# Expert weights of a routed feed-forward layer converted early and parked in DRAM as fp16 pairs, the row buffer packed by tile, and routing split into six tiles and two

## The chip, the cores and the metric

The kernel runs on one core of one Trainium2 chip. The metric is the device time of one execution in microseconds (us). Before the change it is 481.09 us, the median of 3 runs (479.77 to 481.18).

## What is computed

The input is `x`, 4 sequences of 256 tokens with 256 channels. Two gated layers follow one another, each an attention over 64 context keys (16 heads of 16) and a feed-forward part, and each result is added to `x` with a `tanh` gate. The first feed-forward part quantises its rows and uses ternary weights (256 to 1024 to 256, with Silu, Gelu and a layer norm inside). The second attention quantises to int8. The last feed-forward part is the one that the change is about: a shared expert of width 704, and 16 small experts of width 176, of which each token uses 4:

```python
router_logits = x @ gate_w.T
routing_probs = jax.nn.softmax(router_logits.astype(jnp.float32), axis=-1)
topk_w, topk_idx = jax.lax.top_k(routing_probs, K)          # K = 4 of E = 16
topk_w = topk_w / topk_w.sum(axis=-1, keepdims=True)
shared = _silu_mul(x @ shared_gate_up.T, SI) @ shared_down.T
shared = shared * jax.nn.sigmoid(x @ shared_gate_vec.T)
def step(acc, ew):
    w_gu, w_d, cw = ew
    h = _silu_mul(x @ w_gu.T, I)
    return (acc + h @ w_d.T * cw[:, None], None)
```

## The kernel before

**Tiles and stages.** The 1024 tokens are 8 tiles of 128 rows, two tiles (one "batch" b) per sequence. All engines walk one written list, `ORDER`, of stages such as `f_act:2` (Silu and Gelu of batch 2) and each engine runs its share of every stage in that order. An engine never overtakes: an instruction that waits holds up everything behind it on its engine. Stages of several batches are interleaved. The names used below: `h_*`, `q0`, `max0`, `exp0`, `pv0`, `o0`, `go`, `x1` are the first attention; `f_rows`, `f_tr`, `f_up`, `f_act`, `f_stats`, `f_norm`, `f2_rows`, `f2_int`, `f2_tr`, `down`, `x2` the ternary feed-forward part; `x_*`, `q1`, `max1`, `exp1`, `pv1`, `o1`, `p_*`, `wp`, `x3` the second attention; `r_*`, `router`, `lg`, `xhl` prepare the last part.

**GpSimd's small factors.** GpSimd computes the norm factors of each batch (`norm_factor`, L564; `inner_factor`, L579; `rms_factor`, L588) and, in `biased` (L616), the sum of a row and its bias. `inner_factor(b)` gives first the negative mean that ScalarE's squares of `f_stats:b` need as bias, then waits for these squares. `rms_factor(b)` waits for the squares of `f_norm:b`.

**Expert weights.** The matmuls of the experts take each weight as a sum of two fp16 numbers. From t = 32 us SyncE's queue first gathers the 16 experts in DRAM (`wx`, fp32, 86 transfers, L454 to L463), then fills the row buffer `xs` with padding rows (17 transfers), and only then loads the first expert (`load_expert`, L490). Stages `we:0` to `we:9` convert the first ten: ScalarE writes the high half and scales the raw copy (L757, L760), GpSimd subtracts (L628). The last six are converted while the shared expert is computed: ScalarE the high half, VectorE the low one (`low_expert`, L1234 to L1238). Two raw buffers are in use at a time, so the load of expert e waits for the low half of expert e-2.

**Shared expert.** After `ORDER` TensorE computes 12 half-steps n = 0 to 11 (`gate_or_up`, `shared_down`); ScalarE does Silu and the high half of the product, VectorE product and low half. Its fp16 weights are converted on the way.

**Routing.** VectorE and ScalarE do softmax and top-4 of all 8 tiles after `ORDER` (`route_logits`, `route_exp`, `route_top`, `route_weights`). TensorE counts ranks after half-step 1 (`ranks`, L1616). VectorE makes the row numbers in `route_index` (L1288), which stands between the product and the low half of half-step 0. Expert e owns 1024 rows of `xs`, so a table `rti` of first rows per tile is needed (`tile_starts`, `tile_rows`, L1317) and read by SyncE register by register (L531).

**Scatter, expert loop, output.** GpSimd then issues 32 indirect DMAs of 128 rows (L663) into `xs`. When all have landed SyncE loads the 47 tiles of `xs` one by one, TensorE transposes and multiplies them with the expert's weights, and GpSimd adds the rows to one of three accumulators in DRAM (L670). At the end 12 transfers bring the accumulators back, VectorE adds, and 4 transfers write the result.

Of the kernel before, what the change touches and what calls it, by code (L numbers as in the profile page):

```python
# [29 lines left out]
P = 128  # L30
# [26 lines left out]
MAGIC = 12582912.0  # L57
NEG = 1.0e30
# [6 lines left out]
C_BASE = C_TB + NT  # L65
C_END = C_BASE + E
# [5 lines left out]
def selections():  # L72
# [21 lines left out]
def flamingo_kernel(nc, x, ctxT, mask_col, mask_row, gates, proj0, proj1, rows, cols, w1, w2, router, experts,  # L94
                    const32, neg_sel, ident16, spread, out):
    es = ExitStack()
    with es:
# [17 lines left out]
        KH = [part(early, 0, 2048, F16), part(late, 0, 2048, F16)]  # L115
        KL = [part(early, 2048, 2048, F16), part(late, 2048, 2048, F16)]
# [26 lines left out]
        ones_col = part(late, 0, P)  # L143
# [117 lines left out]
        wx = nc.dram_tensor("wx", (E, P, EB), F32, kind="Internal").ap()  # L261
# [7 lines left out]
        def bank_f16(k):  # L269
# [8 lines left out]
        ld_xs = [sem(f"ld_xs{s}") for s in range(NXR)]  # L278
# [48 lines left out]
        def tiles(b):  # L327
# [10 lines left out]
            ternary q0:1 qb0:1 h_stats:2 max_tr0:0 exp0:0 max0:1 pv0:0 h_stats:3 max_tr0:1 o0:0 exp0:1  # L338
            h_rows:2 o_tr:0 pv0:1 weights1 o0:1 go:0 h_tr:2 x1:0 keys1 q0:2 o_tr:1 qb0:2 go:1 h_rows:3
            f_rows:0 h_tr:3 f_tr:0 x1:1 values1 f_up:0 f_act:0 max0:2 f_rows:1 q0:3 qb0:3 max_tr0:2 exp0:2  # L340
            f_tr:1 max0:3 f_up:1 f_stats:0 f_act:1 f_norm:0 pv0:2 f_stats:1 max_tr0:3 f2_rows:0 o0:2 o_tr:2
            exp0:3 f2_int:0 f2_tr:0 pv0:3 f_norm:1 o0:3 go:2 f2_rows:1 x1:2 f2_int:1 f_rows:2 o_tr:3 go:3
            f_tr:2 x1:3 f_up:2 f_rows:3 down:0 we:0 f_act:2 x2:0 f2_tr:1 x_rows:0 f_tr:3 f_up:3 f_stats:2 f_act:3
            down:1 f_norm:2 x2:1 x_tr:0 x_rows:1 we:1 q1:0 x_tr:1 qb1:0 f_stats:3 max1:0 f2_rows:2 q1:1 f2_int:2
            qb1:1 max_tr1:0 f2_tr:2 exp1:0 down:2 we:2 f_norm:3 x2:2 f2_rows:3 x_rows:2 pv1:0 max1:1 x_tr:2 o1:0
            max_tr1:1 p_rows:0 f2_int:3 q1:2 we:3 f2_tr:3 qb1:2 max1:2 down:3 max_tr1:2 exp1:1 p_tr:0 x2:3 wp:0
            x_rows:3 x_tr:3 we:4 x3:0 we:5 pv1:1 o1:1 q1:3 p_rows:1 p_tr:1 we:6 qb1:3 max1:3 max_tr1:3 rinit
            r_rows:0 wp:1 r_tr:0 exp1:2 x3:1 we:7 r_lo:0 r_rows:1 router:0 r_tr:1 we:8 xhl:0 lg:0 pv1:2 o1:2 exp1:3
            router:1 r_lo:1 lg:1 p_rows:2 pv1:3 we:9 p_tr:2 xhl:1 o1:3 p_rows:3 wp:2 p_tr:3 x3:2 r_rows:2 wp:3 r_tr:2
            x3:3 r_lo:2 router:2 lg:2 r_rows:3 shared_w r_tr:3 router:3 xhl:2 lg:3 r_lo:3 xhl:3"""  # L350
# [53 lines left out]
        def pieces(f, n):  # L404

            done = 0
            while done < n:
# [28 lines left out]
        def weights_of(e, low):  # L436
            return we[:, e * WE + low * EB:e * WE + (low + 1) * EB]
# [5 lines left out]
        def _(sp):  # L443
# [28 lines left out]
            for a in range(NACC):  # L472
                load(acc[a].rearrange("(t p) d -> p t d", p=P), zero_row.unsqueeze(1).broadcast_to([P, T + 1, D]), st_init)
            load(wx[:, HB:P, EB - D:EB].rearrange("e p d -> p e d"), zero_row[0:P - HB].unsqueeze(1).broadcast_to([P - HB, E, D]), wx_ready)
            for e in range(E):
                gu = wx[e, :, 0:KC * 2 * EI].rearrange("p (q f) -> p q f", q=KC * 2)
                for c, lo, hi, at in pieces(e * EI, EI):
                    load(gu[:, :, at:at + hi - lo],
                         experts[c, :, 0:KC * 2 * P].rearrange("p (q f) -> p q f", q=KC * 2)[:, :, lo:hi], wx_ready)
                for c, lo, hi, at in pieces(e * EI, P):  # L480
                    load(wx[e, at:at + hi - lo, EB - 2 * D:EB - D], experts[c, lo:hi, KC * 2 * P:WC], wx_ready)
                for c, lo, hi, at in pieces(e * EI + P, EI - P):
                    load(wx[e, 2 * at:2 * (at + hi - lo), EB - D:EB].rearrange("(f r) d -> f r d", r=2),
                         experts[c, lo:hi, KC * 2 * P:WC].unsqueeze(1).broadcast_to([hi - lo, 2, D]), wx_ready)
            for e in range(E):
                load(xs[e * REG:(e + 1) * REG, :].rearrange("(t p) n -> p t n", p=P),
                     pad_row.bitcast(I32).unsqueeze(1).broadcast_to([P, T, ROW // 2]), st_init)
            load(xs[E * REG:XROWS, :], pad_row.bitcast(I32), st_init)

            def load_expert(e):  # L490

                if e >= 2:
                    sp.wait_ge(*low_of(e - 2))
                load(raw_of(e), wx[e], ld_we[e % 2])
# [9 lines left out]
            for e in range(4):  # L504
                load_expert(e)
# [6 lines left out]
            for e in range(4, 10):  # L512
                load_expert(e)
# [420 lines left out]
        def _(dve):  # L934
# [493 lines left out]
            for n in range(NSH):  # L1428
# [10 lines left out]
                elif n == 5:  # L1439
                    tile_masks()  # L1440
# [479 lines left out]
```

## Time and profile before

| | |
|---|---|
| median of 3 runs | 481.09 us |
| the profiled execution | 481.74 us |
| its span, first to last instruction | 479.9 us |
| TensorE / VectorE / ScalarE / GpSimd busy | 352.8 / 307.3 / 244.3 / 206.5 us |
| granted TensorE clock, mean | 0.838 of full speed |
| DMA | 75.98 MB, mean 158 GB/s |
| span of SyncE's first 86 / next 17 transfers | 62.06 / 47.90 us |

"Busy" counts the time in which an engine executes; the rest it waits. The span lacks the 1.84 us that the execution has around it. All times in the rows further down are us from the start of the span. In rows by instruction, the bracket says how long the engine had been idle and what it had waited for; `x2` means two instructions merged into one row.

### The profile page before, as it was taken

To read this page: it belongs to the slowest core of one execution; us is meant where nothing else is said; L and a number is where in the kernel's file an instruction comes from. 1 tells how busy PE (TensorE), PEld (TensorE's weight loads), DVE (VectorE), ACT (ScalarE), POOL (GpSimd) and SP (SyncE) were. 2 spreads that over 40 slices of the span, in tenths; PEclk is the share of its full clock that TensorE was granted. 3 is DMA by queue.
4 is the path that set the end of the run, shared out by engine and by line. 5 is a ranking of instruction groups with operands and counts; after the bars stand their busy time and mean duration, and the time that the engine had idled before them with its cause. 6 is when DMAs were issued, how large, how long until landed. Compare 5 with 4: busy or idle time off the path is not lost.

```text
span 479.9 us, 8214 instructions
## 1 busy us (share of the span) xinstructions
PE 352.8 (74%) x2268; PEld 242.7 (51%) x2268; DVE 307.3 (64%) x900; ACT 244.3 (51%) x465; POOL 206.5 (43%) x245
## 2 busy tenths in 40 slices
PE   0848997675863446957798868999479999999900
PEld 0536784454742124735567754556356666666500
DVE  2698569497684497987862666886525454555406
ACT  1203343798614985736646552445246666666500
POOL 2732148101053242215444321887507767776730
PEclk9987799976886587859857857999869999999955
DMA  6997676699995101003221420565247878887568
GB/s 204 418 387 196 152 185 157 167 375 372 370 372 185 53 1 53 1 1 105 82 73 53 131 74 12 174 207 213 100 124 124 136 124 138 124 135 102 60 118 276
DMA packets 70523, 75.98 MB, mean 158 GB/s; under 512 B 19792, under 2 KB 65360, under 8 KB 69968
## 3 DMA queue, kind: packets, MB, share of 16 engines
q1 hardware_dynamic: 62176, 64.57, 43.4%
q0 software_dynamic: 8304, 10.88, 14.0%
q8 instruction: 21, 0.34, 0.3%
q14 instruction: 22, 0.18, 0.1%
HBM read 40.42 MB, written 44.45 MB: 177 GB/s over the span
## 4 chain that ended last, share of the span: by engine, by line
SPq 30%; PE 23%; issue 13%; DVE 11%; POOL 10%; ACT 6%; DMA 6%; POOLq 1%; ACTq 0%; DVEq 0%
SPq L447 29%; POOL xs L663 6%; PE ps L1604 3%; DMA early<-wx 2%; POOL acc L670 2%; PE ps L1827 2%; PE ps L1815 2%; DMA acc<-qhl,mid 2%; ACT late L912 1%; PE ps L1817 1%; PE ps L1816 1%; DVE late L1471 1%; PE ps L1844 1%; DMA xhl<-acc 1%; PE ps L1613 1%
## 5 line engine op out<-in xcount | busy, mean ns | idle before, releaser
L670 POOL DMA_INDIRECT acc<-qhl,mid x47 | 72.7, 1547 | 43.5 <-ACT qhl L920 18.9
L663 POOL DMA_INDIRECT xs<-early,mid x32 | 37.8, 1183 | 26.3 <-issue 26.3
L920 ACT ACTIVATE qhl<-ps,wT 128x256 f32<-128x256 f32 x47 | 22.3, 474 | 33.6 <-PE ps L1848 28.8
L1471 DVE TENSOR_TENSOR late<-hT,late 128x176 f16<-128x176 f32 x47 | 16.8, 357 | 31.6 <-ACT late L912 31.6
L898 ACT ACTIVATE late<-ps 128x512 f16<-128x512 f16 x47 | 27.1, 576 | 10.5 <-PE ps L1798 10.5
L1815 PE MATMUL ps<-early,late 128*128 x94 | 30.2, 321 | 0.1
L1816 PE MATMUL ps<-early,late 128*128 x94 | 30.1, 321 | 0.0
L1817 PE MATMUL ps<-early,late 128*128 x94 | 30.1, 320 | 0.0
L1478 DVE COPY late<-ps 128x384 f16<-128x384 f16 x47 | 16.8, 357 | 15.9 <-PE ps L1829 15.9
L1088 DVE TENSOR_REDUCE mx<-ps 128x8 bf16<-128x512 f32 x32 | 20.6, 684 | 8.8 <-PE ps L1564 8.6
L628 POOL TENSOR_TENSOR early<-mid,early 128x1216 f16<-128x1216 f32 x6 | 15.1, 2509 | 24.3 <-ACT mid L760 24.3
L568 POOL TENSOR_SCALAR ve<-mv 128x2 f32<-128x2 f32 x16 | 4.7, 292 | 47.7 <-DVE mv L958 47.5
L628 POOL TENSOR_TENSOR early<-early 128x1216 f16<-128x1216 f32 x4 | 10.0, 2490 | 34.2 <-ACT early L760 34.2
L1798 PE MATMUL ps<-idh,early 128*128 128x128 f16 x188 | 19.0, 225 | 7.5 <-DMA early<-xs 7.5
L1458 DVE SCALAR_TENSOR_TENSOR hT<-ps,hT 128x176 f32<-128x176 f32 x47 | 15.5, 331 | 10.2 <-ACT hT L905 10.2
L1590 PE MATMUL ps<-mT,negs 128*128 128x256 bf16 x64 | 21.2, 331 | 0.0
L876 ACT ACTIVATE qhl<-oo 128x512 f16<-128x512 f32 x12 | 7.6, 630 | 24.7 <-DVE oo L1413 24.7
L1741 PE MATMUL ps<-xhl,PT 128*128 128x512 f16 x48 | 19.2, 400 | 0.7 <-ACT xhl L682 0.7
L1798 PEld LDWEIGHTS ps<-idh,early 128*128 128x128 f16 x188 | 14.8, 100 | 9.3 <-issue 7.2
L1742 PE MATMUL ps<-xhl,PT 128*128 128x512 f16 x48 | 19.0, 396 | 0.0
L912 ACT ACTIVATE late<-hT 128x176 f16<-128x176 f32 x47 | 18.3, 390 | 1.2 <-DVE hT L1458 1.2
L1743 PE MATMUL ps<-xhl,PT 128*128 128x512 f16 x48 | 18.7, 390 | 0.0
(296 smaller groups left out, 1151.2 us busy)
## 6 DMA issues: line engine op xcount, KB each, us to landing
xs<-xhl SPq DMA_DIRECT2D x16, 1152.0 KB, 12.0
mid<-wx SPq DMA_DIRECT2D x12, 608.0 KB, 4.0
early<-xs SPq DMA_DIRECT2D x47, 144.0 KB
acc<-xhl SPq DMA_DIRECT2D x3, 1152.0 KB, 18.5
early<-wx SPq DMA_DIRECT2D x4, 608.0 KB, 6.2
PT<-experts SPq DMA_DIRECT2D x6, 384.0 KB, 4.4
early<-w SPq DMA_DIRECT2D x2, 1024.0 KB, 11.3
wx<-experts SPq DMA_DIRECT2D x8, 256.0 KB, 3.4
```

The source lines that it names most:

```text
L447: sp.dma_start(dst, src).then_inc(s, 16)
L628: gp.tensor_tensor(weights_of(e, 1), raw_of(e), weights_of(e, 0), ALU.subtract).then_inc(we_lo, 1)
L663: gp.indirect_dma_start(xs, bass.IndirectOffsetOnAxis(idx[:, t, k:k + 1], 0), XRi[:, t, :], None, bounds_check=XROWS - 1).then_inc(scat_do ...
L670: gp.indirect_dma_start(acc[i % NACC], bass.IndirectOffsetOnAxis(tok[:, i:i + 1], 0), oev[:, i % 4, :], None, bounds_check=(T + 1) * P - 1 ...
L898: nc.scalar.activation(xT[:, i % 3, :], bank_f16(2 + i % 2)[:, 0:2 * D], ACT.Copy).then_inc(xt_evac, 1)
L912: nc.scalar.activation(h16r[:, i % 3, :, 0], th32[:, i % 3, :], ACT.Copy).then_inc(hh_done, 1)
L920: nc.scalar.activation(oev[:, i % 4, :], ps[:, 6 + i % 2, 0:D], ACT.Copy, scale=cwt[:, i:i + 1]).then_inc(out_evac, 1)
L1471: v.tensor_tensor(h16r[:, i % 3, :, 1], th32[:, i % 3, :], h16r[:, i % 3, :, 0], ALU.subtract).then_inc(hl_done, 1)
L1798: ins = tr(bank_f16(2 + i % 2)[:, j * P:(j + 1) * P], XR[:, i % NXR, j * P:(j + 1) * P], idh[:, :])
L1815: mm(o, x(0, k), w(0, k), start=k == 0, stop=False)
L1816: mm(o, x(1, k), w(0, k), start=False, stop=False)
L1817: ins = mm(o, x(0, k), w(1, k), start=False, stop=k == KC - 1)
```

## The change

- SyncE gathers only the 48-row tails of the down weights in DRAM (`wt`). Each expert is then loaded straight from the input into one of two raw buffers (`load_raw`), converted into one of two output buffers, and the finished pair is stored to `wx`, now fp16 (`store_expert`). Later the pairs are loaded to their place in SBUF in three groups (`load_experts`): 0 to 5, 6 to 8, 9 to 15. The raw and output buffers lie in `late` and in `xhl_raw`.
- Stages `ehi:e` and `elo:e` replace `we:e`. For the experts in `BY_ACT` (0 to 4 and 9 to 11) ScalarE writes high half and scaled copy and GpSimd subtracts. For the other eight (5 to 8 and 12 to 15) GpSimd does all three passes. Their places in `ORDER` run from just after `exp0:0` to just before `r_tr:0`. No expert is converted in the shared part any more.
- The first two chunks of the shared weights are converted in stages `shi`, `slo` (ScalarE and GpSimd) instead of `shared_w` (ScalarE and VectorE).
- `xs` is packed: tile i lies at rows 128 i onwards, 6,016 rows in place of 16,512. SyncE loads two tiles with one transfer at a fixed address; `tile_rows` and `rti` are gone. `xs` is filled in 6 parts between the experts' loads.
- Softmax and top-4 run for tiles 0 to 5 (`rz:0`, `rt:0`) inside `ORDER` and for tiles 6 and 7 at its end. TensorE transposes the last batch's routed rows and counts ranks after the gate and up products of half-step 0. `route_index` first makes the tile starts, then the row numbers.
- Token number T p + t instead of 128 t + p goes with each row, so that the last reads of the accumulators find 2 KB in a row.

```diff
-            load(wx ...)  86 transfers, fp32, all experts, then 17 transfers into xs
+            load(wt[:, HB:P, :] ... zero_row ...)
+            for e in range(E):
+                for c, lo, hi, at in pieces(e * EI + P, EI - P):
+                    load(wt[e, ...], experts[c, lo:hi, KC * 2 * P:WC] ..., wt_ready)
+            def load_raw(e):
+                if e >= 2:
+                    sp.wait_ge(we_lo, e - 1)
+                dst = eraw[e % 2]
...
+                load(dst[:, EB - D:EB], wt[e], ld_we[e % 2])
+            def store_expert(e):
+                sp.wait_ge(we_lo, e + 1)
+                load(wx[e], eout[e % 2], st_we[e % 2])
...
+            load_raw(0)
+            load_raw(1)
+            for a in range(NACC):
+                load(acc[a] ... zero_row ...)
+            for e in range(2, E):
+                store_expert(e - 2)
+                load_raw(e)
+                if 2 <= e < 2 + len(xs_parts):
+                    init_rows(*xs_parts[e - 2])
+                if e == 12:
+                    sp.wait_ge(lt_psum, 4 * B)
+                    sp.wait_ge(av_psum, T)
+                    sp.wait_ge(go_psum, T)
+                    load_experts(0, 6)
...
             sp.wait_ge(scat_done, 16 * T * TOP)
-            for i in range(NT):
-                at = sp.value_load(rti[0:1, i:i + 1], min_val=0, max_val=E * REG)
...
-                load(XRi[:, i % NXR, :], xs[bass.ds(at, P), :], ld_xs[i % NXR])
+            for j in range(0, NT, 2):
...
+                load(XRi[:, j % NXR:j % NXR + n, :], xs[j * P:(j + n) * P, :] ..., row_load(j)[0])
...
             def low_expert(e):                      # GpSimd
+                hi, lo = out_of(e, 0), out_of(e, 1)
+                if e in BY_ACT:
+                    gp.wait_ge(*scaled_by_act(e))
+                else:
+                    gp.wait_ge(*loaded(e))
+                    if e >= 2:
+                        gp.wait_ge(*stored(e - 2))
+                    link(gp.tensor_scalar(hi, eraw[e % 2], WS, 0.0, ALU.mult, ALU.add))
+                    link(gp.tensor_scalar(eraw[e % 2], eraw[e % 2], WS, 0.0, ALU.mult, ALU.add))
+                gp.tensor_tensor(lo, eraw[e % 2], hi, ALU.subtract).then_inc(we_lo, 1)
...
             def high_expert(e):                     # ScalarE
                 act.wait_ge(*loaded(e))
+                if e >= 2:
+                    act.wait_ge(*stored(e - 2))
...
             def route_index():                      # VectorE
+                dve.wait_ge(count_psum, 1)
+                step(v.tensor_scalar(tcv, ps[:, 6, 0:E], 63.5, 1.0 / P, ALU.add, ALU.mult))
+                step(v.tensor_scalar(tcv, tcv, MAGIC, None, ALU.add))
+                step(v.tensor_scalar(scan[:, 0, E:2 * E], tcv, -MAGIC, None, ALU.add))
+                for j, d in enumerate((1, 2, 4, 8)):
+                    step(v.tensor_tensor(scan[:, (j + 1) % 2, E:2 * E], ..., ALU.add))
                 dve.wait_ge(rank_psum, 1)
...
```

The part of the new order in which the argument moves (stages that hold no `ehi` or `elo` stand as before):

```
... f_up:1 f_stats:0 ehi:4 f_act:1 elo:4 f_norm:0 elo:5 pv0:2 f_stats:1 max_tr0:3 f2_rows:0 o0:2 o_tr:2
elo:6 exp0:3 f2_int:0 f2_tr:0 pv0:3 f_norm:1 elo:7 o0:3 go:2 f2_rows:1 x1:2 f2_int:1 ehi:9 f_rows:2 o_tr:3 go:3
f_tr:2 x1:3 f_up:2 f_rows:3 down:0 elo:8 f_act:2 x2:0 ...
```

## Rows read from the trace of the kernel before

**Rows 1.** Page, part 4: shares of the chain that ended last, by engine.
```profile
SPq 30%; PE 23%; issue 13%; DVE 11%; POOL 10%; ACT 6%; DMA 6%; POOLq 1%; ACTq 0%; DVEq 0%
```
**Rows 2.** Timeline of SyncE's queue: start, length, instruction, transfers.
```profile
32.04 62.06 SPq L447 DMA_DIRECT2D wx<-experts  x86
94.14 47.90 SPq L447 DMA_DIRECT2D xs<-xhl  x17
```
**Rows 3.** Timeline of ScalarE around the first expert, and of VectorE before it.
```profile
143.33 1.41 DVE L1153 SCALAR_TENSOR_TENSOR early<-ps,dq,early 128x512 f32<-128x512 f32 x2 [0.19 <-PE ps L1613]
...
150.83 1.22 ACT L757 ACTIVATE early<-early 128x1216 f16<-128x1216 f32 x1 [11.87 <-DMA early<-wx]
...
158.98 1.04 ACT L836 ACTIVATE early<-early 128x1024 f32<-128x1024 f32 x1
```
**Rows 4.** Chain of waits in order of time, 195 to 255 us: start, length.
```profile
198.61 1.11 ACT early L757
199.75 1.23 ACT early L760
201.05 2.50 POOL early L628
...
218.44 2.48 POOL early L628
...
251.59 1.11 ACT early L757
```
**Rows 5.** Groups by line: GpSimd's passes. Busy us, mean ns.
```profile
L628 POOL TENSOR_TENSOR early<-early 128x1216 f16<-128x1216 f32 x4 | 10.0, 2490 | 34.2 <-ACT early L760 34.2
L600 POOL TENSOR_SCALAR early<-mid,c 128x512 f16<-128x512 f32 x8 | 5.4, 692 | 0.1
L610 POOL TENSOR_SCALAR early<-mid,vm 128x128 f32<-128x128 f32 x8 | 2.9, 369 | 0.0
```
**Rows 6.** Timelines of GpSimd and ScalarE, 108 to 132 us.
```profile
109.91 1.15 ACT L733 ACTIVATE mid<-early,fsum 128x1024 bf16<-128x1024 f32 x1 [1.25 <-POOL fsum L583]
...
124.67 0.69 POOL L593 TENSOR_TENSOR zz<-zz,eh 128x2 f32<-128x2 f32 x1
131.80 0.64 ACT L682 ACTIVATE oT<-ps 128x256 f32<-128x256 f32 x2
```
**Rows 7.** Stretches: length, then busy us of PE, PEld, DVE, ACT, POOL, then clock and DMA.
```profile
100.00:120.00 20.00, 13.78 (x87) 10.80 (x86) 16.89 (x26) 17.47 (x26) 2.09 (x6) 0.66 1.09 373
120.00:140.00 20.00, 16.54 (x83) 13.26 (x80) 14.03 (x43) 9.21 (x17) 4.50 (x9) 0.83 1.09 371
```
**Rows 8.** Page, part 6: one kind of gather transfer, count, KB, us to landing.
```profile
wx<-experts SPq DMA_DIRECT2D x8, 256.0 KB, 3.4
```
**Rows 9.** Timeline of VectorE: the same instruction beside GpSimd's L628, and alone.
```profile
201.36 2.61 DVE L1122 TENSOR_SCALAR cen<-X,mv 128x256 f32<-128x256 f32 x2
...
223.85 0.62 DVE L1122 TENSOR_SCALAR cen<-X,mv 128x256 f32<-128x256 f32 x2
```
**Rows 10.** Timelines of VectorE and GpSimd in the scatter.
```profile
311.89 1.42 DVE L1237 SCALAR_TENSOR_TENSOR early<-mid,early 128x1216 f16<-128x1216 f32 x1
...
312.12 2.04 POOL L663 DMA_INDIRECT xs<-early,mid  x1 [0.30 <-issue]
314.46 0.97 POOL L663 DMA_INDIRECT xs<-early,mid  x1 [0.30 <-issue]
```
**Rows 11.** Timelines: VectorE's row numbers, TensorE's last product of the shared expert.
```profile
296.55 0.18 DVE L1298 TENSOR_SCALAR mid<-m 128x32 int32<-128x32 f32 x1
...
342.52 0.27 PE L1757 MATMUL ps<-PT,qhl 128*128 128x256 f16 x1
```
**Rows 12.** Chain of waits in order of time: end of the scatter, and of the output.
```profile
344.10 2.44 DMA xs<-early,mid
...
348.66 2.17 DMA early<-xs
...
469.46 5.84 DMA xhl<-acc
```

More of the change, by code:

```diff
@@ L142, in flamingo_kernel @@
         ones = sb("ones", [P, P], BF16)
-        ones_col = part(late, 0, P)
+        ones_col = part(late, 3 * EB, P)
         vm = sb("vm", [P, 2, B, 2])
@@ L342, in flamingo_kernel @@
[L342 to L350, printed above, removed]
+            ternary q0:1 qb0:1 h_stats:2 max_tr0:0 exp0:0 ehi:0 max0:1 pv0:0 h_stats:3 max_tr0:1 elo:0 o0:0 exp0:1
@@ new lines, in flamingo_kernel @@
+            h_rows:2 o_tr:0 pv0:1 ehi:1 elo:1 weights1 o0:1 go:0 h_tr:2 x1:0 keys1 q0:2 o_tr:1 qb0:2 go:1 h_rows:3
+            f_rows:0 h_tr:3 f_tr:0 ehi:2 x1:1 values1 ehi:3 elo:2 f_up:0 f_act:0 elo:3 max0:2 f_rows:1 q0:3 qb0:3 max_tr0:2 exp0:2
+            f_tr:1 max0:3 f_up:1 f_stats:0 ehi:4 f_act:1 elo:4 f_norm:0 elo:5 pv0:2 f_stats:1 max_tr0:3 f2_rows:0 o0:2 o_tr:2
+            elo:6 exp0:3 f2_int:0 f2_tr:0 pv0:3 f_norm:1 elo:7 o0:3 go:2 f2_rows:1 x1:2 f2_int:1 ehi:9 f_rows:2 o_tr:3 go:3
@@ new lines, in flamingo_kernel @@
+            f_tr:2 x1:3 f_up:2 f_rows:3 down:0 elo:8 f_act:2 x2:0 f2_tr:1 x_rows:0 f_tr:3 f_up:3 f_stats:2 f_act:3
+            down:1 f_norm:2 elo:9 x2:1 x_tr:0 ehi:10 x_rows:1 q1:0 x_tr:1 qb1:0 f_stats:3 elo:10 max1:0 f2_rows:2 q1:1 f2_int:2
+            qb1:1 max_tr1:0 f2_tr:2 exp1:0 down:2 f_norm:3 ehi:11 x2:2 elo:11 f2_rows:3 x_rows:2 pv1:0 max1:1 x_tr:2 o1:0
+            max_tr1:1 p_rows:0 elo:12 f2_int:3 q1:2 f2_tr:3 qb1:2 max1:2 down:3 elo:13 max_tr1:2 exp1:1 p_tr:0 x2:3 wp:0
+            x_rows:3 x_tr:3 x3:0 elo:14 pv1:1 o1:1 q1:3 p_rows:1 p_tr:1 qb1:3 max1:3 max_tr1:3 rinit r_rows:0 wp:1 elo:15 r_tr:0
@@ L351, in flamingo_kernel @@
+            exp1:2 x3:1 r_lo:0 r_rows:1 router:0 r_tr:1 xhl:0 lg:0 pv1:2 shi:0 slo:0 o1:2 exp1:3 router:1 r_lo:1 lg:1
+            p_rows:2 pv1:3 p_tr:2 xhl:1 shi:1 slo:1 o1:3 p_rows:3 wp:2 p_tr:3 x3:2 r_rows:2 wp:3 r_tr:2 x3:3 r_lo:2 router:2
+            lg:2 rz:0 r_rows:3 rt:0 r_tr:3 router:3 xhl:2 lg:3 rz:1 r_lo:3 xhl:3 rt:1"""
         order = [(w.split(":")[0], int(w.split(":")[1]) if ":" in w else None) for w in ORDER.split()]
@@ L488, in _ @@
[L488 to L494, printed above, removed]
+                    load(dst[at:at + hi - lo, EB - 2 * D:EB - D], experts[c, lo:hi, KC * 2 * P:WC], ld_we[e % 2])
+                if e == 0:
+                    sp.wait_ge(wt_ready, 16 * (sum(tails) + 1))
+                load(dst[:, EB - D:EB], wt[e], ld_we[e % 2])
@@ L496, in load_shared, with load_experts @@
+            def store_expert(e):
+                sp.wait_ge(we_lo, e + 1)
+                load(wx[e], eout[e % 2], st_we[e % 2])
+            def load_experts(first, last):
+                for e in range(first, last):
+                    sp.wait_ge(*stored(e))
+                    load(we[:, e * WE:(e + 1) * WE], wx[e], we_ready)
             def load_shared(c):
```

341 lines of the change are left out of this document (156 added, 185 removed).

## The prediction, made before the changed kernel was run

> **What bounds the kernel now.** I read the chain of waits first. By engine its largest share is SyncE's queue, 30% [rows 1], which names no arithmetic at all. The timeline of that queue says what it is [rows 2]: 86 gathers take 62.06 us (0.72 each), 17 fills of the row buffer 47.90 us, and only at 142.0 can the first expert be loaded. ScalarE has stood still since 138.96 and waits 11.87 us for it [rows 3]. Before that point the other engines set the time; SyncE is on the chain only because its end meets ScalarE there. Behind it the chain goes through ScalarE's and GpSimd's conversions in several places [rows 4]. From 297.8 on it is GpSimd's 32 scatters, then one load, then 47 tiles of the experts at about 2.2 us each, then the output. So the change touches four things: the stall, the conversions before the shared expert, the scatter, the end.
>
> **The stall, first effect.** Without the wait, Silu of `f_act:2` comes next, and its data are late next: VectorE ends them at 144.74 [rows 3]. In the trace, second Silu, table load and two Gelus take 4.4 us; so Gelu ends at 149.2 in place of 160.0 [rows 3]: **-10.8 us**. Bounds: -11.9 - 2.45 if nothing were late, -8 if 2.8 us of VectorE's work, until now hidden in the stall, come to light.
>
> **Conversions that leave the chain.** Rows 4 show a conversion by ScalarE (L757 and L760, 198.61 to 200.98: 2.4), GpSimd's subtraction behind it (2.50), another before `down:3` (2.48) and one on ScalarE before `r_tr:1` (2.5): **-9.9 us**: each was waited for by what followed. Bounds: -5 if half reappears as another wait, -12 if two more (`we:8`, `we:6`) were on it. The six conversions in the shared part are not on this sum, see the scatter.
>
> **Conversions that come in.** Those up to `ehi:3` cost ScalarE nothing: it waits for TensorE or VectorE around them. Three places cost.
> - `ehi:4` stands between `f_stats:0` and `f_act:1`, where ScalarE hardly rests (17.47 us busy of 20 [rows 7]): +2.45.
> - `elo:5` stands on GpSimd between `rms_factor(0)` and the mean of batch 1. In the trace that mean ends at 109.88 and ScalarE starts at 109.91, after waiting 1.25 us for it [rows 6]. Everything behind it on ScalarE (`f_stats:1`, `mT`, `exp0:3`) waits for the whole of `elo:5`. Its price: the subtraction is 2.49 us. No 128x1216 scale pass on GpSimd is in the trace. Lower bound 1.3 us (128x128 takes 0.369, 128x512 0.692, and the line through both gives 1.3 [rows 5]), upper bound 2.49, the two-input pass of this size. The nearer row by operation is the scale pass, so I take 1.3: 1.3 + 1.3 + 2.49 + gaps = 5.3. **+5.3**, up to +7.6.
> - `ehi:9` on ScalarE needs expert 9, whose buffer is free when `elo:7` is done. `elo:7` starts at `rms_factor(1)`'s end (125.36 before), takes 5.3, then SyncE issues one store and five loads at 0.72 (4.3) and the last lands up to 3.4 us later [rows 2, 8]: 13.0. ScalarE got to this place 6.4 us after 125.36 [rows 6]. So it waits 6.6 and converts 2.45: **+9.0**. Behind it stand `o_tr:3`, `go:3`, `x1:3`, `f_up:2`. From +4 (loads landing in 2 us and issued at once) to +12.
>
> Together +16.7: the stall of rows 3 moves rather than goes.
>
> Behind that place stand five more conversions by GpSimd alone (8, 12 to 15) and three subtractions (9 to 11). They do not fit into every gap, and they hold up VectorE: a pass of 0.62 us took 2.61 when GpSimd's subtraction began first [rows 9]. Bounds 0 and 8 x 2.5 = 20. `elo:12`, `elo:13` lie in idle time of GpSimd, the locks of `elo:14`, `elo:15` fall where `we:5`, `we:6` locked before. I take 0.9 each, **+7**.
>
> The Trainium skill (SBUF — State Buffer, "SBUF: two separate sides") says that VectorE and GpSimd share one port pair as an exclusive lock, held for a whole instruction. By that rule this change, which moves passes to GpSimd, pays for them in VectorE's time too, up to the upper bound just given. The trace agrees [rows 9].
>
> Sum until the shared part: -10.8 - 9.9 + 16.7 + 7 = **+3.0 us**.
>
> **Other moved work.** Fewer bytes (`xs` 6,016 rows, not 16,512) cost the engines nothing and give nothing: the 17 fills ran beside work. The first raw loads find ScalarE idle after `exp0:0`; if the 20 tail transfers queue behind the weights, at most +3. `shared_w` did not delay the router; `shi`, `slo` neither (0, at most +2).
>
> **Routing.** Tiles 0 to 5 early and the ranks one half-step sooner would bring the row numbers (296.73 [rows 11]) forward, but `route_index` still stands behind VectorE's product 0, which waits for Silu 0. Silu 0 now comes after the last row transposes and their evacuation on ScalarE, then table load; and four scans and a rounding, about 1.4 us, move ahead of the row numbers. TensorE starts 2.2 us sooner (no wait for `xhl:3`), so I count **0**, between -3 and +2.
>
> **Scatter.** A scatter takes 0.97 us, but 2.04 when VectorE's conversion L1237 runs [rows 10]: it ends 0.85 us after that pass does. Over the six passes the excess I add up is 1.1 + 1.25 + 0.4 + 0.55, so **-3.2** (0 to -5). The shared expert ends at 342.8 [rows 11], and 3.4 us of sums on VectorE overlap it down to 344.5, so it can become the bound only if more than 5 us go.
>
> **First tile.** Between the landing of the last scatter (344.10 + 2.44) and the load that ended the wait lie 2.1 us of register work; the load lands in 2.17 [rows 12]. With fixed addresses **-1.3** (0 to -2).
>
> **Expert loop.** 47 tiles as before: 0, between -2 and +2, since accumulator rows of one scatter now lie 8 KB apart.
>
> **Output.** Half as many pieces of twice the size: the last transfer took 5.84 [rows 12]; **-1.0** (0 to -2.5).
>
> Sum: +3.0 - 3.2 - 1.3 - 1.0 = -2.5, on the profiled 481.74: 479.2. The median is 0.65 lower than this execution: **478.6 us**.
>
> **Rivals.**
> 1. **The two new waits hide.** If the mean of batch 1 or expert 9 isn't what comes last (for it: between 120 and 140 ScalarE is busy only 9.21 of 20 us, against it: the stretch before, which feeds this one, 17.47 of 20 [rows 7]), 5.3 and 5.5 go: 467.8.
> 2. **GpSimd becomes the bound (slower).** If a scale pass costs 2.49, each conversion by GpSimd alone costs 2.4 more, and four of them stand in the path (`elo:5`, `elo:7` through the load, `elo:8`, `elo:15`): +9.6, 488. The gain of 2.5 is gone from 1.6 us a pass on (4 x 2 x 0.3), and from 1.8 on the kernel is slower by more than a measurement misses. For it: the late factors of rows 6; against it: rows 5, where a scale pass is 0.6 of a two-input pass at 128x512.
> 3. **The scatters don't get shorter.** Other VectorE passes (12 products' low halves, 4 shared chunks) meet them instead: -3.2 goes, 481.8, no change.
>
> **Chances.** Forecast 0.40 (its own range 474 to 483), rival 1 0.22, rival 2 0.24, rival 3 0.14. Below about 0.3% (1.4 us) a change of this kernel can't be told from none. Faster: three quarters of the forecast, all of rival 1, a little of rival 3: 0.54. Same: 0.18. Slower 0.28. Range 468 to 489.
>
> **What would show it.** ScalarE's idle time before its conversion of expert 9 should be about 6 us, waiting for a DMA, and before the squares of `f_stats:1` 5 to 6 us, waiting for GpSimd; GpSimd's scale pass 1.3 us; the 32 scatters should take 44 us in place of 47.3; `idx` should come within 3 us of the same distance from the last router product. The forecast fails if the router's last product comes before its old 284.4 by more than 5 us, or after it by more than 9.

## The result, and the profile after

The kernel after takes 487.19 us (median of 4 executions, 484.26 to 490.35), the kernel before 480.56 us (479.77 to 481.18): ratio 1.014, 95% interval 1.0074 to 1.0206. The change makes the kernel **slower by 1.4%**; forecast was 478.6, 0.5% faster. A second series gave 486.84 (8 executions) against 482.92 (19): 1.0085, interval 1.0048 to 1.0121. Both series say slower; what follows compares each kernel with the kernel before of its own series.

The profiled execution of after took 484.26 us (span 482.4), the least of its four. Shares of the chain that ended last, by engine, for [rows 1]:

```profile
PE 33%; DVE 22%; issue 17%; POOL 10%; ACT 9%; DMA 5%; SPq 2%; POOLq 0%; ACTq 0%; DVEq 0%
```

SyncE's queue is gone from it, 2% in place of 30%. VectorE went from 11% to 22%. ScalarE's timeline, for [rows 3] and [rows 6] (start, length, the bracket as before):

```profile
114.12 1.15 ACT L773 ACTIVATE mid<-early,fsum 128x1024 bf16<-128x1024 f32 x1 [6.29 <-POOL fsum L606]
...
134.72 0.38 ACT L868 ACTIVATE th<-ps 128x256 f32<-128x256 f32 x1 [5.48 <-PE ps L1716]
...
141.06 1.22 ACT L788 ACTIVATE xhl<-late 128x1216 f16<-128x1216 f32 x1 [1.97 <-DMA late<-wt]
...
154.88 1.06 ACT L872 ACTIVATE early<-early 128x1024 f32<-128x1024 f32 x1 [3.05 <-DVE early L1189]
...
160.19 1.04 ACT L875 ACTIVATE early<-early 128x1024 f32<-128x1024 f32 x1
```

The wait of 11.87 us for the first expert is gone, and Gelu of `f_act:2` still ends at 161.2, where it ended at 160.0. On the way there are 6.29 us of waiting for GpSimd, whose timeline shows why:

```profile
108.86 1.21 POOL L659 TENSOR_SCALAR xhl<-late 128x1216 f16<-128x1216 f32 x1
110.15 1.21 POOL L660 TENSOR_SCALAR late<-late 128x1216 f32<-128x1216 f32 x1
111.44 2.49 POOL L661 TENSOR_TENSOR xhl<-late,xhl 128x1216 f16<-128x1216 f32 x1
113.89 0.19 POOL L606 TENSOR_SCALAR fsum<-fsum 128x2 f32<-128x2 f32 x1
```

That is `elo:5`, ahead of the mean of batch 1. A scale pass takes 1.21 us. The largest single loss lies elsewhere, between 208 and 219, and neither ScalarE's nor GpSimd's waits show it. GpSimd there converts experts 11, 12 and 13, with the bias sum of `x2:3` (1.50 us) in between, almost without a pause:

```profile
208.13 2.49 POOL L661 TENSOR_TENSOR xhl<-late,xhl 128x1216 f16<-128x1216 f32 x1 [0.21 <-ACT late L790]
210.70 1.21 POOL L659 TENSOR_SCALAR late<-late 128x1216 f16<-128x1216 f32 x1
211.99 1.21 POOL L660 TENSOR_SCALAR late<-late 128x1216 f32<-128x1216 f32 x1
213.28 2.48 POOL L661 TENSOR_TENSOR late<-late 128x1216 f16<-128x1216 f32 x1
215.72 1.50 POOL L648 TENSOR_TENSOR xbp<-X,early 128x256 f32<-128x256 f32 x2
217.26 1.21 POOL L659 TENSOR_SCALAR xhl<-late 128x1216 f16<-128x1216 f32 x1
```

and VectorE at the same time works through the small passes that scale the rows of batch 2:

```profile
208.27 2.36 DVE L1218 TENSOR_TENSOR sK<-sR,zz 128x2 f32<-128x2 f32 x1
210.55 0.15 DVE L1242 TENSOR_TENSOR sA<-am,rs 128x2 f32<-128x2 f32 x1
210.74 1.19 DVE L1243 TENSOR_SCALAR sA<-sA 128x2 f32<-128x2 f32 x1
211.96 0.17 DVE L1247 RECIPROCAL sK<-sA 128x2 f32<-128x2 f32 x1
212.16 1.04 DVE L1249 TENSOR_TENSOR sK<-sK,rs 128x2 f32<-128x2 f32 x1
213.23 3.40 DVE L1254 TENSOR_SCALAR qf<-cen,sK 128x256 f32<-128x256 f32 x2
216.56 2.05 DVE L1259 TENSOR_SCALAR nrm<-qf,sA 128x256 f32<-128x256 f32 x2
```

A pass over 128x2 elements that takes 0.16 us alone lasts 2.36: it begins 0.14 us after GpSimd's subtraction and ends when that does. The next ones meet the next GpSimd pass, and so on. The same stretch before, from the same `sK` on, shows them undisturbed:

```profile
205.57 0.16 DVE L1182 TENSOR_TENSOR sK<-sR,zz 128x2 f32<-128x2 f32 x1
205.81 0.16 DVE L1206 TENSOR_TENSOR sA<-am,rs 128x2 f32<-128x2 f32 x1
206.00 0.17 DVE L1207 TENSOR_SCALAR sA<-sA 128x2 f32<-128x2 f32 x1
206.21 0.17 DVE L1211 RECIPROCAL sK<-sA 128x2 f32<-128x2 f32 x1
206.41 0.16 DVE L1213 TENSOR_TENSOR sK<-sK,rs 128x2 f32<-128x2 f32 x1
206.60 0.62 DVE L1218 TENSOR_SCALAR qf<-cen,sK 128x256 f32<-128x256 f32 x2
207.13 0.61 DVE L1223 TENSOR_SCALAR nrm<-qf,sA 128x256 f32<-128x256 f32 x2
```

The next reduction on VectorE starts 2.1 us after this `sK` before, 10.3 us after it now: 8.2 us, with VectorE recorded as busy throughout. Last, VectorE before `x3:2`, and the GpSimd passes it waits for:

```profile
278.09 1.64 POOL L666 TENSOR_TENSOR late<-late 128x768 f16<-128x768 f32 x1 [11.37 <-ACT late L797]
279.68 1.41 POOL L648 TENSOR_TENSOR xbp<-X,rbb 128x256 f32<-128x256 f32 x2
```

```profile
280.50 1.10 DVE L1233 SCALAR_TENSOR_TENSOR X<-ps,dq,xbp 128x256 f32<-128x256 f32 x2 [3.43 <-issue]
```

The bias sum `xbp` stands behind `slo:1`, and that behind ScalarE's two passes over the second shared chunk. "issue" names no releaser here; the sum's end at 280.4 does.

The end of the chain of waits, for [rows 12], and the group of the scatters:

```profile
346.31 2.45 DMA xs<-early,mid
348.78 2.97 DMA early<-xs
351.88 0.38 PE ps L1823 x4
...
471.31 6.44 DMA xhl<-acc
```

```profile
L703 POOL DMA_INDIRECT xs<-early,mid x32 | 33.2, 1039 | 25.7 <-DVE mid L1340 16.3
```

Laying both traces side by side, instruction by instruction, gives how late after is at each place (start in after less start in before, us). The last column names what moved it since the row above; these are readings of the trace, and the experiments test some of them:

| place | late by | what moved it |
|---|---|---|
| tanh of batch 0, 60 | -2.8 | TensorE's clock, see the last section |
| Silu of batch 1, 100 | -0.8 | `ehi:4`: +1.9 |
| squares of `f_stats:1`, 114 | +4.2 | `elo:5`: +5.0 |
| tanh of `go:2`, 135 | +7.2 | `elo:6`, `elo:7`: +3.0 |
| behind `ehi:9`, 143 | +11.6 | its load 1.97, its passes 2.4: +4.4 |
| Gelu of `f_act:2`, 160 | +1.2 | the stall gone: -10.4 |
| integers of `f2_rows:2`, 193 | +4.7 | `elo:8`, `elo:10`: 1.8 and 1.7 |
| VectorE, centring of x2:2, 207 | +2.8 | `we:2` gone: -2.0 |
| VectorE, maxima, 219 | +10.9 | `elo:11` to `elo:13`: +8.2 |
| VectorE, X of x2:3, 231 | +9.0 | `we:3` gone: -1.9 |
| VectorE, 253 | +11.7 | `elo:14`: +2.7 |
| VectorE, 277 | +3.7 | `we:4` to `we:9` gone, and 3.3 of TensorE's clock: -8.0 |
| last router product, 292 | +7.5 | `slo:1`: +3.7 |
| first scatter, 304.59 | +6.8 | row numbers: -0.7 |
| last scatter, 346.31 | +2.2 | shorter scatters: -4.6 |
| last scatter-add, 461.06 | +1.3 | first tile -0.2, loop -0.7 |
| end of the span | +2.5 | output: +1.2 |

### The profile page after: what moved, and what is told of

Its sections match the earlier page's. It is cut to its first block, busy times and chain, and to the rows that moved or that the text cites. A ratio compares the mean times of both kernels' runs of the same rounds, so it can differ in the third digit from the quotient of the medians.

```text
span 482.4 us, 7964 instructions
## 1 busy us (share of the span) xinstructions
PE 341.6 (71%) x2263; PEld 238.6 (49%) x2268; DVE 319.5 (66%) x892; ACT 235.9 (49%) x459; POOL 240.0 (50%) x269
## 4 chain that ended last, share of the span: by engine, by line
PE 33%; DVE 22%; issue 17%; POOL 10%; ACT 9%; DMA 5%; SPq 2%; POOLq 0%; ACTq 0%; DVEq 0%
POOL xs L703 6%; PE ps L1631 3%; PE ps L1622 3%; DVE mx L1124 2%; SPq L452 2%; PE ps L1840 2%; PE ps L1852 2%; PE ps L1714 2%; PE ps L1841 2%; PE ps L1842 2%; PE ps L1566 2%; POOL acc L710 2%; DMA acc<-qhl,mid 2%; PE ps L1823 1%; PE ps L1716 1%
## 5 line engine op out<-in xcount | busy, mean ns | idle before, releaser
L710 POOL DMA_INDIRECT acc<-qhl,mid x47 | 72.7, 1547 | 42.6 <-ACT qhl L956 17.4
L703 POOL DMA_INDIRECT xs<-early,mid x32 | 33.2, 1039 | 25.7 <-DVE mid L1340 16.3
L1124 DVE TENSOR_REDUCE mx<-ps 128x8 bf16<-128x512 f32 x32 | 20.5, 682 | 4.6 <-PE ps L1582 4.5
L1605 PE MATMUL ps<-qhl,early 128*128 128x256 f16 x64 | 18.9, 295 | 6.2 <-ACT mT L755 3.1
L1582 PE MATMUL ps<-early,qhl 128*128 128x512 f16 x32 | 13.7, 451 | 12.6 <-DVE mx L1124 12.6
L661 POOL TENSOR_TENSOR xhl<-late,xhl 128x1216 f16<-128x1216 f32 x8 | 19.9, 2490 | 4.7 <-ACT late L790 4.4
L661 POOL TENSOR_TENSOR late<-late 128x1216 f16<-128x1216 f32 x8 | 20.4, 2552 | 1.7 <-ACT late L790 1.4
L722 ACT ACTIVATE hT<-ps 128x256 f32<-128x256 f32 x24 | 8.3, 381 | 25.4 <-PE ps L1531 25.3
L1763 PE MATMUL ps<-xhl,late 128*128 128x512 f16 x48 | 19.2, 400 | 0.4 <-ACT xhl L722 0.4
L1439 DVE SCALAR_TENSOR_TENSOR oo<-ps,oo 128x512 f32<-128x512 f32 x12 | 8.3, 691 | 16.8 <-PE ps L1765 13.4
L1764 PE MATMUL ps<-xhl,late 128*128 128x512 f16 x48 | 19.0, 396 | 0.0
```

Source lines behind the costliest of these rows:

```text
L661: gp.tensor_tensor(lo, eraw[e % 2], hi, ALU.subtract).then_inc(we_lo, 1)
L703: gp.indirect_dma_start(xs, bass.IndirectOffsetOnAxis(idx[:, t, k:k + 1], 0), XRi[:, t, :], None, bounds_check=XROWS - 1).then_inc(scat_do ...
L710: gp.indirect_dma_start(acc[i % NACC], bass.IndirectOffsetOnAxis(tok[:, i:i + 1], 0), oev[:, i % 4, :], None, bounds_check=(T + 1) * P - 1 ...
L1124: v.tensor_reduce(mx[:, u, :].rearrange("p (i c k) -> p c i k", i=4, k=2)[:, c], ps[:, c, :].rearrange("p (i k m) -> p i k m", i=4, k=2), ...
L1763: mm(ps[:, bank, :], wpart(wh, slot, k, j), xhl[:, 0, k, tok], start=k == 0, stop=False)
L1764: mm(ps[:, bank, :], wpart(wh, slot, k, j), xhl[:, 1, k, tok], start=False, stop=False)
```

## Experiments

Twelve runs. Times are medians; the kernel before stood at 482.9 to 483.2 in all of them. Differences from the kernel after are taken from its 486.84. The profiled executions differ from early on, whatever the edit: at the first `tanh` (60 us) the thirteen other profiles lie between 2.8 us ahead of the first profile of before and 1.9 behind it. So the traces below are compared from a place ahead of the edit on.

**The kernel after again.** 

> The kernel after the change, once more. Its four executions lay between 484.26 and 490.35 us, those of the kernel before between 479.77 and 481.18. Theory (the spread follows TensorE's granted clock in the stages before the router): again 484 to 490, and the profile shows the first attention's exponentials either 2 to 3 us ahead of the kernel before, as in the profile of 484.26, or level with it, and the total rises by as much. Rival (one disturbed execution): all within 1.5 us, at 487.

Measured: 486.84 (483.70 to 489.41). The spread is real. The profiled execution, 487.67, runs nearly level with the first profile until 264 and then differs in TensorE's products (last section), not in the first attention, where I expected it.

**GpSimd's conversions away, all but those of experts 0 and 1.** 

> The kernel after, with GpSimd's passes over experts 2 to 15 cut from 1,216 columns to 8, so that the low halves (and eight high halves) are not computed; every wait, load, store and ScalarE pass stands. It measures all that GpSimd's conversions cost. Theory: -5 (the mean of batch 1), -3 (120 to 140 us), -2 to -4 (expert 9's load), -1.8 (squares of f_stats:2), -1.8, -8.2 (206 to 219), -2.7 (expert 14): -20 to -25, 462 to 467. Rival 1 (other waits are right behind them): -8, 479. Rival 2 (the clock or DMA did it): no change, 487.

```diff
-                hi, lo = out_of(e, 0), out_of(e, 1)
+                hi, lo, src = out_of(e, 0), out_of(e, 1), eraw[e % 2]
+                if e in (2, 3, 4, 5, 6, 7, 8, 9, 10, 11, 12, 13, 14, 15):
+                    hi, lo, src = hi[:, 0:8], lo[:, 0:8], src[:, 0:8]
...
-                gp.tensor_tensor(lo, eraw[e % 2], hi, ALU.subtract).then_inc(we_lo, 1)
+                gp.tensor_tensor(lo, src, hi, ALU.subtract).then_inc(we_lo, 1)
```

Measured: 459.19, ratio to before 0.951 (0.948 to 0.954). GpSimd's conversions cost the kernel after **27.6 us**. The theory is right in kind and a little small: it had 20 to 25. Both rivals fall. In the profiled execution the distance to the first profile of after goes from 1.3 us late at 99 to 23.1 early at 303, 24.4 us. The terms that this run takes away, by the table of the next section and the 1.97 us of waiting at `ehi:9`, add up to the same: 5.0 + 2.0 + 17.4. But for this cost the change would stand 23.7 us below the kernel before.

**Three of them away.** 

> The kernel after, with GpSimd's passes over experts 11, 12 and 13 alone cut to 8 columns (their low halves, and the high halves of 12 and 13, are not computed). Theory (between 206 and 219 us VectorE's small passes before the rounding of x2:2 wait one by one for GpSimd's long ones, 8.2 us in all): -6 to -8 against the kernel after, 479 to 481, and these passes take 0.2 to 0.6 us each again. Rival (the exponentials and maxima of the second attention are right behind, on TensorE): -2, 485.

Measured: 482.32, 4.5 us less than the kernel after, where 6 to 8 were expected. In VectorE's timeline:

```profile
209.42 0.16 DVE L1220 TENSOR_TENSOR sK<-sR,zz 128x2 f32<-128x2 f32 x1
209.50 0.16 DVE L1244 TENSOR_TENSOR sA<-am,rs 128x2 f32<-128x2 f32 x1
209.69 0.17 DVE L1245 TENSOR_SCALAR sA<-sA 128x2 f32<-128x2 f32 x1
```

Each of these passes takes its own time again (only the pair on `qf`, beside the bias sum, still takes 1.61), and this execution goes from 1.2 us late against after at 209 to 6.2 early at 215: 7.4 us at the place. Then 4.4 of them are lost again in the second attention by 298, of it 3.2 between 259 and 268. The mechanism is shown by this; the 8.2 us are its price at the place, and about half of that is its price at the end.

**Scale passes to ScalarE.** 

> The kernel after, with ScalarE doing high half and scaled copy of all 16 experts and GpSimd only the subtraction; expert 8's ScalarE part stands where expert 9's did, and that one stands before the Silu of batch 2. Theory (GpSimd's passes and their hold on VectorE ate the gain): 8 x 2.4 us fewer on GpSimd; of the 8.2 us that VectorE lost between 206 and 219 about half comes back, half of the 1.8 us before the squares of f_stats:2, 1.3 us at expert 14, and ScalarE pays up to 5 us for it: 481 to 484. Rival (ScalarE is the scarce engine): 488 to 491.

```diff
-BY_ACT = (0, 1, 2, 3, 4, 9, 10, 11)
+BY_ACT = tuple(range(16))
-f_norm:0 elo:5 ... elo:6 ... elo:7 ... f2_int:1 ehi:9 ... elo:8 f_act:2 ... elo:12 ... elo:13 ... elo:14 ... elo:15
+f_norm:0 ehi:5 elo:5 ... ehi:6 elo:6 ... ehi:7 elo:7 ... f2_int:1 ehi:8 ... elo:8 ehi:9 f_act:2 ... ehi:12 elo:12 ... (13 to 15 alike)
```

Measured: 478.85, ratio to before 0.993 (0.990 to 0.996): 8.0 us less than after, more than the theory's 3 to 6, and faster than before. ScalarE took 16 more passes at a net gain; the rival falls. Of the 8.2 us at 208 some 6 come back: GpSimd's only pass left in that stretch is the subtraction of expert 11, and only one VectorE pass, of 2.37 us, is long beside it.

**The low half by VectorE.** 

> The kernel after, with ScalarE writing the high half of every expert (one pass) and VectorE the low half in one pass of scale and subtraction (1.42 us in rows 10), GpSimd none. Theory (what GpSimd's conversions cost is far more than the same work costs VectorE): the 27 us of GpSimd go, 16 x 1.42 = 22.7 us of VectorE come, of which about half lies in its idle time: 486.8 - 27.6 + 11 = 470, between 466 and 476. Rival (VectorE is then the bound and all 22.7 are seen): 482.

Measured: 480.09, with a wide spread (473.29 to 483.44). The ratio of 0.990 (0.984 to 0.995) goes by the three shortest executions alone, whose middle one is 478.79. Both are nearer to the rival's 482 than to 470: of the 27.6 us that GpSimd's absence gives, 6.8 to 8.1 are left, so that some 20 of VectorE's 22.7 are seen at the end. What parts the execution of 473 from the others was not found.

**`elo:5` behind `f_stats:1`.** 

> The kernel after with elo:5 behind f_stats:1 on GpSimd, so that the mean of batch 1 no longer waits for it. Theory: ScalarE's squares of f_stats:1 start at 109, 5 us sooner, but elo:5 to elo:7 and with them the load of expert 9 come 3 to 5 us later, so ScalarE waits for that load again: -2, 485, between 482 and 487. Rival (the 5 us are kept to the router): 482.

Measured: 490.24, 3.4 us more than after. The squares do start earlier, after 1.26 us of waiting in place of 6.29, and by 139 us the gain is lost. VectorE's and GpSimd's timelines in this kernel:

```profile
118.13 5.64 DVE L1199 SCALAR_TENSOR_TENSOR early<-early,fsum 128x1024 f32<-128x1024 f32 x2
123.69 5.63 DVE L1203 SCALAR_TENSOR_TENSOR early<-early,rs 128x1024 f32<-128x1024 f32 x2
```

```profile
120.53 2.18 POOL L659 TENSOR_SCALAR late<-late 128x1216 f16<-128x1216 f32 x1
122.78 2.05 POOL L660 TENSOR_SCALAR late<-late 128x1216 f32<-128x1216 f32 x1
124.92 3.33 POOL L661 TENSOR_TENSOR late<-late 128x1216 f16<-128x1216 f32 x1
```

Each of these pairs of VectorE passes takes 2.47 alone, and the GpSimd passes 1.21, 1.21 and 2.49. Now `elo:5` and `elo:6` both meet them, and both engines take turns. Against the second profile of after this execution is 2.1 us late at 105, ahead of the edit, 3.0 early at 122 and 1.8 late from 145 on: moving this conversion moved the place where VectorE pays and gave 0.2 us. Most of the 3.4 us between the medians is therefore not shown to be the edit's; in the profiled execution it stands ahead of it.

**`slo:1` later.** 

> The kernel after, with GpSimd's part of the second shared chunk (slo:1) moved behind its bias sums of wp:3. Theory (it holds the bias sum of wp:2 until 280.4 and so x3:2 by 3.4 us, since it waits for ScalarE's passes at 276 to 278): the router 3 to 3.5 us earlier, 483.5 against 486.9. Rival (x3:2 waits for its products just as long): no change, 487.

```diff
-... xhl:1 shi:1 slo:1 o1:3 p_rows:3 wp:2 p_tr:3 x3:2 r_rows:2 wp:3 r_tr:2 ...
+... xhl:1 shi:1 o1:3 p_rows:3 wp:2 p_tr:3 x3:2 r_rows:2 wp:3 slo:1 r_tr:2 ...
```

Measured: 485.30, 1.5 us less. In VectorE's timeline the wait before `x3:2` is gone; X follows the pass ahead of it, which ends at 282.2:

```profile
282.11 0.87 DVE L1233 SCALAR_TENSOR_TENSOR X<-ps,dq,xbp 128x256 f32<-128x256 f32 x2
```

3.5 us at the place, as expected; of the medians 1.5 remain, less than the spread of either kernel.

**Fills behind the loads, in the kernel before.** 

> The kernel before with one edit: the 17 fills of the row buffer stand behind the loads of experts 0 to 3 in SyncE's queue instead of ahead of them. It removes the stall of rows 3 and nothing else. Theory: the stall is worth what the prediction gave it, -10.8 us, so 469.8, with expert 0 loaded before 139 and the first raw copy scaled without a wait. Rival: the fills now run from 135 to 183, beside the loads, and later stages take the gain back: 475 to 481.

Measured: 478.56, ratio 0.991 (0.988 to 0.994), -4.4 us. The rival was right. SyncE's queue and ScalarE show what took the rest:

```profile
138.00 34.71 SPq L447 DMA_DIRECT2D early<-wx  x4
172.75 50.48 SPq L447 DMA_DIRECT2D xs<-xhl  x17
223.48 30.48 SPq L447 DMA_DIRECT2D mid<-wx  x6
```

```profile
231.63 1.22 ACT L757 ACTIVATE early<-mid 128x1216 f16<-128x1216 f32 x1 [10.22 <-DMA mid<-wx]
```

The third and fourth load wait for raw buffers, of which the second comes free at 172, so the fills ran from 173 to 223, and expert 4 was late. Against before, VectorE went from 1.9 us late at 143 to 7.6 early at 166, and was 1.9 late again at 246.

**Fills in two groups.** 

> The kernel before with ten fills of the row buffer ahead of the first experts' loads, in SyncE's idle time from 94 us, and seven between the loads of experts 1 and 2. In the version with all 17 behind the fourth load expert 4 was late: ScalarE waited 10.22 us for it at 231. Theory (the stall is worth 7.5 us at 221, and only that late load took it back): 471 to 475, no wait of ScalarE for a load at 231. Rival (something else behind it takes the gain, such as TensorE's clock): 477 to 479.

```diff
-            for e in range(E):
+            for e in range(10):
+                load(xs[e * REG:(e + 1) * REG, :] ..., st_init)
...
+            load_expert(0)
+            load_expert(1)
+            for e in range(10, E):
                 load(xs[e * REG:(e + 1) * REG, :] ..., st_init)
             load(xs[E * REG:XROWS, :], pad_row.bitcast(I32), st_init)
...
-            for e in range(4):
-                load_expert(e)
+            load_expert(2)
+            load_expert(3)
```

Measured: **471.23**, ratio 0.977 (0.974 to 0.981), -11.7 us. ScalarE's timeline at the first expert:

```profile
138.02 1.22 ACT L763 ACTIVATE early<-early 128x1216 f16<-128x1216 f32 x1 [1.21 <-DMA early<-wx]
```

ScalarE waits for no load at 231. In the profiled execution the place of the stall itself gives 9.6 us (VectorE 2.2 early at 139, 11.7 at 162); the other 2.2 stand ahead of it, in the first attention. The version with all 17 fills behind gives the same there, so the stall is worth nearly what the prediction gave it, 10.8, and 17 transfers in another place take it away. No conversion has to move.

**The row buffer's part of the change alone.** 

> The kernel before with the row-buffer part of the change alone: rows packed by tile (6,016 in place of 16,512), six fills in place of 17, two tiles loaded by one transfer at a fixed address, tile starts computed ahead of the row numbers. Experts' weights are gathered, loaded and converted as before. Theory (the small fills end SyncE's queue near 112 us, before the first expert can be loaded at 134.7, so the stall of rows 3 goes without moving any conversion): -11.7 as for the reordered fills, +1.4 for the tile starts ahead of the row numbers, -0.3 at the first tile: 472, between 469 and 475. Rival (the moved conversions were needed for it): 480.

Measured: **472.14**, ratio 0.981 (0.977 to 0.986), -11.1 us. Its queue of SyncE:

```profile
93.70 13.26 SPq L449 DMA_DIRECT2D xs<-xhl  x6
133.31 11.80 SPq L449 DMA_DIRECT2D early<-wx  x3
```

Six fills end at 107 in place of 142, and the first load then waits for its buffer, not for the queue. The place of the stall gives 9.6 us here too. Its 32 scatters are busy 37.5 us, 37.8 in before: packing hardly shortens them.

**VectorE passes back beside the scatters.** 

> The kernel after, with six VectorE passes of scale and subtraction over 128x1216 (results used by nobody) put back into the shared part where the kernel before converted experts 10 to 15. Theory (the 32 scatters got shorter, 33.2 us busy in place of 37.9, because those passes were gone): the scatters take 37 to 38 us again and the total rises by 4 to 5, to 491. Rival (they got shorter because the rows are packed): 33 us, and 487 to 488.

Measured: 492.12, ratio 1.019, +5.3 us on after. From the first to the last scatter it is 44.45 us, against 41.7 in after and 46.3 in before; the scatters' group:

```profile
L703 POOL DMA_INDIRECT xs<-early,mid x32 | 36.0, 1125 | 26.1 <-DVE mid L1340 16.6
```

2.7 of the 4.6 us come back, less than the theory's 4 to 5 and not the rival's nothing. The passes' effect is shown; what makes up the other 1.9 us of the shorter scatter stays open. Of the 5.3 us between the medians the passes have 2.7 by the trace: the profiled execution is 2.6 us behind the second profile of after at 70 us already, long before them.

**The old token numbering.** 

> The kernel after with token number 128 t + p again and the last reads of the accumulators in 1 KB rows as before. Theory (the new numbering made the end 1.2 us longer, from +1.3 to +2.5 against the kernel before): 485.6. Rival (the reads in 2 KB rows are quicker and something else lengthened the end): 488.

Measured: 488.72, which the median cannot tell from 486.84. The traces can: from the start of the last scatter-add to the end of the span this kernel takes 20.0 us, the four profiles of before and its variants 20.1 to 20.5, and the nine others with the new numbering 21.1 to 21.7. The new numbering costs some 1.2 us at the end (the means of the two groups of profiles).

## Why the prediction was wrong

The sign missed. By its own steps, all in us:

| step | predicted | measured |
|---|---|---|
| stall | -10.8 | -10.4 |
| `ehi:4` | +2.45 | +1.9 |
| `elo:5` | +5.3 | +5.0 |
| `ehi:9` | +9.0 | +4.4 |
| conversions that leave | -9.9 | -11.9, of it some 3 by the clock |
| later conversions and locks | +7 | +17.4 |
| shared chunks | 0 | +3.7 |
| early loads, clock | 0 | -2.8 |
| row numbers | 0 | -0.7 |
| scatter | -3.2 | -4.6 |
| first tile | -1.3 | -0.2 |
| expert loop | 0 | -0.7 |
| output | -1.0 | +1.2 |
| sum | -2.5 | +2.5 (rounded terms 2.3) |

**The step that failed is the price of the later conversions.** I named the mechanism, bounded it by 0 and 20, and took 0.9 for each of eight conversions. The terms of 17.4 are `elo:6` and `elo:7` 3.0, `elo:8` and `elo:10` 3.5, `elo:11` to `elo:13` 8.2, `elo:14` 2.7. The prediction's term covers only what stands behind `ehi:9`: like for like it is 14.4 in place of 7, and the 3.0 of `elo:6` and `elo:7` had no term at all.

My argument for the small price was that `elo:12` and `elo:13` "lie in idle time of GpSimd". That is true and beside the point: what pays is VectorE, which is on the path there (22% of the whole chain, and by its timeline busy without a gap at this place). [rows 9] show one pass held once, by 2.0 us. What they don't show is that three or four GpSimd passes in a row hold one short VectorE pass each, so that the cost goes by the GpSimd passes, each with its length, that a dependent chain of short VectorE passes meets, not by the number of conversions. The run with three conversions cut shows it at this place, the one with the scale passes on ScalarE shows it by degrees (one pass left, one VectorE pass held), and the one with fourteen conversions cut gives the whole, 27.6. The split of the 17.4 over the other places is read from the traces and not tested one by one.

The Trainium skill (SBUF — State Buffer, "SBUF: two separate sides") says that whichever of the two starts first holds the shared pair for its whole instruction; the trace agrees in both directions, with 2.36 us for a VectorE pass of 0.16 and 3.33 us for a GpSimd pass of 2.49. The second number is from the run with `elo:5` behind `f_stats:1`. Taken at each late GpSimd pass and not once for each conversion, the rule would have moved my term towards its upper bound, and 14.4 of 20 was measured.

**Rival 2** gave 488 and named GpSimd, but through a scale pass of 2.49 us. It takes 1.21; its time came out nearly right by another cause, and it is not what happened. GpSimd is busy 240 of 482 us and didn't become the bound. That the time came near to this rival's is luck. **Rival 3** (the scatters don't get shorter) is out: they take 41.7 us from first to last start in place of 46.3.

**`ehi:9`: a term mis-sized.** The chain behind it is as I had it: last load issued 3.5 us after `elo:7` ended at 135.34, landed at 141.06, 5.7 after in place of 7.7. ScalarE reached the place 8.8 us after `elo:7` began (130.27 to 139.09), not 6.4, because `elo:7` itself held VectorE ahead of `go:2` (2.15 us for a pass at 133.21). So it waited 1.97, not 6.6: a smaller term here, paid in the row of the later conversions.

**Shared chunks: missed.** I counted `shi` and `slo` as nothing, at most +2, and 3.7 was measured: I didn't ask what stands behind `slo:1` on GpSimd: the bias sum of `wp:2`.

**Scatter, first tile, output.** The scatter term was too small by 1.4 (the excesses listed add up to 3.3, not 3.2). At the first tile I misread [rows 12]: the load at 348.66 is that of the second tile. The first tile's was issued at 347.53, 1.0 us after the landing, and TensorE started on it at 349.73. So less register work stood in the way than the 2.1 us I counted. It did go (the load starts 0.02 us after the last landing), but the load of two tiles took 2.97, and TensorE starts on the first at 351.88, 2.15 later than before, as late as the last scatter. The output had the wrong sign: from the last scatter-add to the end it is 21.3 us in place of 20.1, and the run with the old numbering takes it back. The last transfer alone (6.44 for 5.84) doesn't show this, as it takes 6.18 in that run and 6.43 in the one with the row buffer's part, both with the old numbering.

**The router as a sign.** The forecast was to fail if the last router product came more than 9 us late. It came 7.5 late, where the sum up to there said +3.0: the sign was set too wide to show the miss.

**The median.** I took it 0.65 below the profiled execution. After's lies 2.9 above its own, which was the best of four, and before's 1.2 below: 2.5 between the profiled executions, 6.6 between the medians.

**What held.** The stall's worth (10.4 for 10.8), the 5.3 for `elo:5` (the scale pass predicted as 1.3 took 1.21), and the row numbers' distance from the router. Rival 1 (the two new waits hide) is out: 6.29 and 1.97 us are both there.

## What to carry to other kernels

Before moving work to an idle engine, look at which other engine its passes hold up and whether that one is on the path: here GpSimd's idle time was free and VectorE's was not, and 54 us of its passes (14 x 2.49 and 16 x 1.21) cost 27.6. A change of many parts may hold one small part that gives the whole gain: 17 fills in another place of a queue, or six in their stead, gave 2.3% and 1.9%, and the price of the moved conversions was more than that. A wait behind a queue is first to be tried by reordering the queue.

## What the runs showed of the hardware

**TensorE's clock parts executions of the same kernel.** In the first attention the products of before took 0.42 us at 37 to 41 us and those of after 0.27. From 20 to 30 us both profiles have the higher level throughout, with TensorE busy 4.6 of 10 us, and from 30 to 35 both fall partly to the lower level (0.62 and 0.68). From 35 to 40 before is still there (0.50) and after is back (0.98). The granted clock from 40 to 60 us is 0.79 of full speed before and 0.91 after, a mean over the two levels of 1.2 and 2.4 GHz (windows of PE: length, busy, count, clock, DMA share, GB/s):

```profile
40.00:60.00 20.00, 18.75 (x126) 0.79 0.63 148
```

```profile
40.00:60.00 20.00, 18.10 (x131) 0.91 0.94 310
```

It is not the change that does it: the profile of the kernel before with reordered fills in two groups has 0.92 there and is 2.2 us early at 60, and that of after with six passes added has 0.79 and is level with before. The same happens from 265 to 275 us between the two profiles of after itself:

```profile
265.00:275.00 10.00, 9.49 (x89) 0.96 0.46 164
```

```profile
265.00:275.00 10.00, 10.00 (x66) 0.69 0.14 36
```

This is worth 3.3 us: the second profile is level at 264 and 3.3 late at 273. Before that, TensorE was busy 10.82 of 15 us (240 to 255) in the first and 9.73 in the second. The executions of after at clock 0.851 took 483.7 and 484.3, those at 0.839 took 489.4 and 490.4. Why one execution is granted the higher level and another not stays open.

**Not every VectorE pass is held by GpSimd.** The passes over SBUF data by TENSOR_TENSOR and TENSOR_SCALAR in the stretch at 208 us, and by SCALAR_TENSOR_TENSOR at 120 us (4.70 us for 2.47), are; RECIPROCAL (0.17 at 133.01, inside GpSimd's pass from 132.85 to 135.34, where the TENSOR_SCALAR at 133.21 takes 2.15) and the reductions from PSUM (from 218.53, beside GpSimd's passes at 218.55 and 219.84) keep their time.
